# Norm scaling of the attention queries moved to GpSimd, with negated row maxima and unscaled exponentials

### Which function is being tuned?

```python
def l2norm(t):
    return t / jnp.clip(jnp.linalg.norm(t, axis=-1, keepdims=True), 1e-12)
...
q = l2norm(q) * qs
k = l2norm(k) * ksc
q, k = rotary_xpos(q, k)
...
bq = q.reshape(b, h, w, WINDOW, d) * QK_SCALE
...
sim = jnp.einsum('bhwid,bhwjd->bhwij', bq, bk)
sim = jnp.where(mask, -jnp.finfo(sim.dtype).max, sim)
attn = jax.nn.softmax(sim, axis=-1)
out = jnp.einsum('bhwij,bhwjd->bhwid', attn, bv)
```

### What does the change do?

Pool now scales the query rows as well as the key rows by the inverse norm (`scale_rows`, two operations where there was one), and it also puts the floor under the sums of squares, which DVE did. PE's turning of the query rows waits for the scaled rows rather than for the rotated ones. DVE's reduction writes the row maxima negated straight into the bias, and the operation that multiplied them by the inverse norm is gone. The exponentials no longer take a scale operand. Pool's write of the inverse norm no longer waits for the exponentials of two items back.

```diff
--- before.py
+++ after.py
@@ -314,7 +314,6 @@
         kT = [asb(f"kT{i}", [128, 4, SEQ]) for i in range(2)]
 
 
-        mx = [asb(f"mx{i}", [128, 4]) for i in range(2)]
         nb = [asb(f"nb{i}", [128, 4]) for i in range(2)]
         pr = [asb(f"pr{i}", [128, 4, 128]) for i in range(2)]
         pT = [asb(f"pT{i}", [128, 4, 128]) for i in range(2)]
@@ -335,11 +334,11 @@
 
         front, tb, sc, op = psum[0:2], psum[2:4], psum[4:6], psum[6:8]
         (ht_done, hl_done, qk_done, sqk_done, ss_done, ssm_done, lss_done, est_done, step_done, rn_done,
-         rot_done, add_done, kn_done, tq_done, tk_done, qT_done, kT_done, v_done, vs_done, s_done, mx_done,
+         rot_done, add_done, qn_done, kn_done, tq_done, tk_done, qT_done, kT_done, v_done, vs_done, s_done,
          nb_done, p_done, tp_done, pT_done, o_done, rd_done, on_done, to_done, oT_done, wo_done, xr_done,
          hs_done, ac_done, asq_done, avar_done, aln_done, arstd_done, ahn_done, ahf_done, hf_done, hfl_done) = [
              sem("a_" + n) for n in (
-                 "ht hl qk sqk ss ssm lss est step rn rot add kn tq tk qT kT v vs s mx nb p tp pT o rd on to oT "
+                 "ht hl qk sqk ss ssm lss est step rn rot add qn kn tq tk qT kT v vs s nb p tp pT o rd on to oT "
                  "wo xr hs ac asq avar aln arstd ahn ahf hf hfl").split()]
         (g_done, ge_done, mid_done_f, w2_done, xo_done, fo_done, fT_done, so_done) = [
             sem("f_" + n) for n in "g ge mid w2 xo fo fT so".split()]
@@ -500,8 +499,14 @@
                 pool.tensor_tensor(rot_a[t][:, c, :], rot_a[t][:, c, :], rot_b[t][:, c, :],
                                    ALU.add).then_inc(add_done, 1)
 
+            def floor_sums(e, t):
+
+                k = 2 * e + t
+                pool.wait_ge(ss_done, k + 1)
+                after(pool, step_done, 4 * (k - 2) + 2)
+                pool.tensor_scalar(ssm[t][:, :], ss[t][:, :], SUM_FLOOR, None, ALU.max).then_inc(ssm_done, 1)
+
             def newton(e, t):
-
 
                 k = 2 * e + t
                 pool.wait_ge(est_done, k + 1)
@@ -513,19 +518,20 @@
                                        ALU.add if n == 2 else ALU.mult).then_inc(step_done, 1)
                 pool.wait_ge(step_done, 4 * k + 4)
 
-                after(pool, p_done, 4 * (e - 2) + 2 * t + 2)
                 after(pool, kn_done, 2 * (e - 2) + t + 1)
                 pool.tensor_tensor(rn[e % 2][t][:, :], rn_est[t][:, :], rn_step[t][:, :],
                                    ALU.mult).then_inc(rn_done, 1)
 
-            def scale_key(e, t):
+            def scale_rows(e, t):
 
                 pool.wait_ge(add_done, 4 * e + 2 * t + 2)
                 pool.wait_ge(rn_done, 2 * e + t + 1)
-                k3 = rot_a[t][:, 1, :].rearrange("p (h d) -> p h d", h=HEADS)
-                pool.tensor_tensor(
-                    k3, k3, rn[e % 2][t][:, HEADS:].unsqueeze(2).broadcast_to([128, HEADS, DH]),
-                    ALU.mult).then_inc(kn_done, 1)
+                for c, scaled in enumerate((qn_done, kn_done)):
+                    rows = rot_a[t][:, c, :].rearrange("p (h d) -> p h d", h=HEADS)
+                    pool.tensor_tensor(
+                        rows, rows,
+                        rn[e % 2][t][:, c * HEADS:(c + 1) * HEADS].unsqueeze(2).broadcast_to([128, HEADS, DH]),
+                        ALU.mult).then_inc(scaled, 1)
 
             def norm_rest(e):
 
@@ -544,21 +550,24 @@
             shift_rest(1)
             add_rotated(0, 0, 0)
             add_rotated(0, 0, 1)
+            floor_sums(0, 0)
             newton(0, 0)
-            scale_key(0, 0)
+            scale_rows(0, 0)
             add_rotated(0, 1, 0)
             add_rotated(0, 1, 1)
             for b in SLOTS:
                 if has(b):
+                    floor_sums(b, 1)
                     newton(b, 1)
-                    scale_key(b, 1)
+                    scale_rows(b, 1)
                 if has(b + 2):
                     shift_rest(b + 2)
                 if has(b + 1):
                     add_rotated(b + 1, 0, 0)
                     add_rotated(b + 1, 0, 1)
+                    floor_sums(b + 1, 0)
                     newton(b + 1, 0)
-                    scale_key(b + 1, 0)
+                    scale_rows(b + 1, 0)
                     add_rotated(b + 1, 1, 0)
                     add_rotated(b + 1, 1, 1)
                 if b in LOW_PARTS:
@@ -780,9 +789,8 @@
                 act.wait_ge(nb_done, q + 1)
                 after(act, tp_done, q - 1)
                 for k in range(4):
-                    h = 2 * k + hp
                     last = act.activation(pr[hp][:, k, :], sc[hp][:, k * 128:(k + 1) * 128], ACT.Exp,
-                                          scale=rn[e % 2][t][:, h:h + 1], bias=nb[hp][:, k:k + 1])
+                                          bias=nb[hp][:, k:k + 1])
                 last.then_inc(p_done, 1)
 
             def keep_heads(e, t):
@@ -1089,22 +1097,14 @@
                 after(dve, ssm_done, k - 1)
                 dve.tensor_reduce(ss[t][:, :], sqk[t][:, :].rearrange("p (h d) -> p h d", d=DH),
                                   AX.X, ALU.add).then_inc(ss_done, 1)
-                dve.wait_ge(ss_done, k + 1)
-                after(dve, rn_done, k - 1)
-                dve.tensor_scalar(ssm[t][:, :], ss[t][:, :], SUM_FLOOR, None, ALU.max).then_inc(ssm_done, 1)
 
             def maxima(e, t, hp):
 
                 q = 4 * e + part(t, hp)
                 dve.wait_ge(s_done, q + 1)
-                after(dve, nb_done, q - 1)
-                dve.tensor_reduce(mx[hp][:, :], sc[hp][:, :].rearrange("p (k j) -> p k j", k=4),
-                                  AX.X, ALU.max).then_inc(mx_done, 1)
-                dve.wait_ge(mx_done, q + 1)
                 after(dve, p_done, q - 1)
-                dve.wait_ge(rn_done, 2 * e + t + 1)
-                dve.scalar_tensor_tensor(nb[hp][:, :], mx[hp][:, :], -1.0,
-                                         rn[e % 2][t][:, hp:HEADS:2], ALU.mult, ALU.mult).then_inc(nb_done, 1)
+                dve.tensor_reduce(nb[hp][:, :], sc[hp][:, :].rearrange("p (k j) -> p k j", k=4),
+                                  AX.X, ALU.max, negate=True).then_inc(nb_done, 1)
 
             def keep_probs(e, t, hp):
 
@@ -1498,7 +1498,7 @@
 
             def turn_query(e, t):
 
-                pe.wait_ge(add_done, 4 * e + 2 * t + 1)
+                pe.wait_ge(qn_done, 2 * e + t + 1)
 
                 after(pe, qT_done, 2 * e + t)
                 after(pe, pT_done, 4 * e - 2 + 2 * t)
```

### Where does the old version spend its time?

The page is one execution under the profiler, slowest core; times in us unless marked ns, Lnnn a source line. Parts: engine busy times, 40 slices in busy tenths (PEclk is TensorE's granted clock), DMA queues, the critical chain, the costliest instruction groups (busy, mean ns, idle before and its releaser), DMA issues.

```text
span 438.0 us, 5900 instructions; the slowest of 8 cores (433.9 to 438.0 us)
## 1 busy us (share of the span) xinstructions
PE 345.2 (79%) x1849; PEld 225.3 (51%) x1849; DVE 367.4 (84%) x537; ACT 259.2 (59%) x518; POOL 190.8 (44%) x219
## 2 busy tenths in 40 slices
PE   4845582885755877485889998999999999999965
PEld 2612230321212322132457876878787887887844
DVE  3569999999999999998667895897989898895742
ACT  2885553865343445241366582786877878796743
POOL 2032544467555545456427381552827164442000
PEclk9985876888685969877795995999999999999998
DMA  7660000000000000000000000000000000000000
GB/s 140 185 154 1 1 0 0 0 0 1 0 0 0 1 1 1 0 0 0 0 1 0 2 2 0 2 0 2 2 1 1 1 1 1 2 13 1 13 13 12
DMA packets 10189, 6.14 MB, mean 14 GB/s; under 512 B 4801, under 2 KB 9263, under 8 KB 10159
## 3 DMA queue, kind: packets, MB, share of 16 engines
q1 hardware_dynamic: 10015, 5.70, 5.3%
q0 software_dynamic: 144, 0.07, 0.2%
HBM read 5.31 MB, written 0.52 MB: 13 GB/s over the span
## 4 chain that ended last, share of the span: by engine, by line
DVE 33%; PE 26%; issue 23%; ACT 10%; SPq 6%; POOL 1%; DMA 0%; POOLq 0%; DVEq 0%; ACTq 0%
DVE hst L986 10%; PE bank L1457 9%; DVE hst L980 6%; SPq L400 5%; PE bank L1496 3%; ACT dA L585 3%; PE bank L1530 2%; DVE rot_b L1079 2%; PE bank L1641 2%; PE bank L1576 2%; DVE mx L1101 2%; DVE cv L949 2%; PE bank L1572 2%; ACT pr L784 2%; DVE ss L1090 1%
## 5 line engine op out<-in xcount | busy, mean ns | idle before, releaser
L455 POOL TENSOR_TENSOR hst<-hst,cs 128x1024 f32<-128x1024 f32 x32 | 77.1, 2408 | 80.3 <-DVE hst L986 76.0
L986 DVE TENSOR_TENSOR_SCAN hst<-dA,hst 128x1024 f32<-128x1024 f32 x32 | 105.1, 3285 | 1.1
L1412 PE MATMUL bank<-hst,ident 128*128 128x512 f32 x128 | 75.1, 718 | 10.2 <-DVE z L994 6.9
L585 ACT ACTIVATE dA<-delta,a_neg 128x510 f32<-128x510 f32 x64 | 42.5, 712 | 33.1 <-DVE hst L986 31.4
L1457 PE MATMUL bank<-wqkv,hT 128*128 128x512 f32 x144 | 52.6, 480 | 7.7 <-DVE rot_b L1079 7.2
L784 ACT ACTIVATE pr<-bank,nb,rn 128x128 f32<-128x128 f32 x128 | 48.5, 476 | 10.1 <-DVE nb L1106 10.0
L1412 PEld LDWEIGHTS bank<-hst,ident 128*128 128x128 f32 x128 | 29.4, 233 | 42.2 <-issue 27.3
L500 POOL TENSOR_TENSOR rot_a<-rot_a,rot_b 128x512 f32<-128x512 f32 x32 | 40.5, 1277 | 10.4 <-DVE rot_b L1079 9.8
L590 ACT ACTIVATE cs<-bank 128x512 f32<-128x512 f32 x32 | 19.0, 594 | 37.0 <-POOL hst L455 29.9
L980 DVE TENSOR_TENSOR hst<-du,bank 128x1024 f32<-128x1024 f32 x32 | 38.3, 1196 | 0.1
L1457 PEld LDWEIGHTS bank<-wqkv,hT 128*128 128x128 f32 x144 | 27.9, 210 | 16.2 <-issue 6.8
(11 more groups left out here) (170 smaller groups left out, 743.3 us busy)
## 6 DMA issues: line engine op xcount, KB each, us to landing
wqkv_whole<-in_wqkv SPq DMA_DIRECT2D x2, 768.0 KB, 8.5
w_whole<-in_w SPq DMA_DIRECT2D x2, 341.0 KB
wo<-in_wo SPq DMA_DIRECT2D x1, 512.0 KB
out<-so SPq DMA_DIRECT2D x4, 128.0 KB, 1.8
wmod<-in_wmod SPq DMA_DIRECT2D x1, 384.0 KB, 5.8
xin<-in_x SPq DMA_DIRECT2D x2, 128.0 KB, 3.1
w_in<-in_W_in SPq DMA_DIRECT2D x1, 256.0 KB, 6.3
xin<-in_x SPq DMA_DIRECT2D x1, 256.0 KB, 9.8
```

The source lines that it names most:

```text
L455: pool.tensor_tensor(tile, tile, cs[n % 2][:, :].unsqueeze(1).broadcast_to([128, HALVES, TOK]), ALU.mult).then_inc(hc_done, 1)
L585: last = act.activation(dA[r][:, k, :, 1:], seqs(delta[pair][:, k, :])[:, :, 1:], ACT.Exp, scale=a_neg[:, k, n:n + 1])
L986: dve.tensor_tensor_scan(flat, dA[r][:, :, :, :].rearrange("p k b s -> p (k b s)"), flat, 0.0, ALU.mult, ALU.add).then_inc(scan_done, 1)
L1412: last = pe.matmul(yp[k][:, :], ident[:, :], hst[n % RING][:, k, :], start=(n == 0), stop=(n == STATE - 1))
```

### How long did it take before?

| what | value |
|---|---|
| time, median of 3 runs | 440.57 us (438.87 to 443.22) |
| the profiled execution, slowest core | span 438.0 us |
| PE busy | 345.2 us (79%) |
| DVE busy | 367.4 us (84%) |
| ACT busy | 259.2 us (59%) |
| Pool busy | 190.8 us (44%) |
| `newton` of a second half starts on Pool at | 301.54, 326.75, 351.64, 376.51, 400.46 us |

### What did the forecast say?

The prediction took PE, busy at full clock, as the attention stage's limit: 2.4 + 0.3 - 0.6, about 2.1 us a beat, 14.7 us over seven beats, less about 1 us, gave 440.6 + 14 = 454 us, range 446 to 462.

### Faster or slower?

The edit cost 5.4% of the run time.

The changed kernel takes 464.65 us, median of 4 runs (463.71 to 467.4), against 441.22 us for the kernel before (4 runs): 1.054 times the time, 95% interval 1.050 to 1.058. It is slower by 23.4 us, the way that was forecast, but by two thirds more than the 14 us of the forecast.

The account below looks back on a forecast made before the run.

Parts of the forecast that it names:

- The hole: Second-half query turn on PE: waits for Pool's scaled query rows, starts 2.4 us later each beat, and nothing fills the gap.
- The strongest way to the other side: Attention stage: 2.6 us saved on DVE bring the refinement forward as much as the query waits; 439 us (within 1%: 0.09).
- the sum: Attention-stage beat: 2.4 + 0.3 - 0.6, about 2.1 us a beat, over seven beats 14.7 us.
- The first half: First half of each item: extra floor and scaling take about 1.3 us on Pool, mostly hidden by slack; 0.3 us counted.
- The gains: Attention-stage beat: lighter DVE gives at most 0.5 us, earlier exponentials a little; 0.6 us a beat taken off.
- further savings at the start and end: Start and end, outside the steady beats: DVE's savings show there, about 1 us off the total.

### Why the direction was right and the size was wrong

**The main cause.** PE's turning of the query rows in the second half of each item now waits for rows that Pool scales only after its refinement of the inverse norm. In the kernel before the turn stood 0.19 us behind the refinement's first step; now it stands 2.65 us behind it, and PE, whose list holds everything else behind the turn, has a hole of 2.1 to 3.3 us in each beat (the time from one item to the next, 24.8 us before) from the third item on. Adding that wait alone to the kernel before, with no other part of the change, took it from 441.41 to 462.84 us; the whole change brings it to 464.65. With the whole change but that wait (the query rows turned unscaled, Pool's work kept) the kernel took 442.36 us.

**The hole: right.** The prediction put it at 2.4 us a beat and said that nothing behind it on PE's list fills it. The trace after shows 2.29 us ahead of a typical turn, and 15.3 us over the stage (six holes of 2.1 to 3.3 us and one wait of 0.5), where PE's waits for rotated and scaled rows had been 1.4 us in all. The strongest way to the other side was that DVE's savings would pull the refinement forward by as much as the query waits. They didn't: ahead of that turn the floored sums of squares were there at 329.6 us and ACT took them up only at 336.1, behind its gelu rows, which waited for PE. The savings gave back about 1.0 us a beat: with the wait alone an undisturbed beat takes 27.4 us, with the whole change 26.4.

**The step that failed: the sum priced the hole at its own length, at full clock.** It read that PE ran at full clock, took the 2.4 us as the hole's whole cost, and came to 2.1 us a beat, 14 us in all. The hole can cost a second time. On the slowest core, behind four of the six holes, at once or within 2 us of their end, the granted clock fell from 1.00 to 0.50, that is from 2.4 to 1.2 GHz. Behind the one looked at most closely it stayed there for some 6 us, in which eight score products took 2.07 us for 1.16. With ten products of no use put into the hole, and every wait of the changed kernel kept, the clock stayed at 1.00 behind the turns and the time fell from 464.65 to 453.83 us. So the loss of 23.4 us splits into about 11.5 us that stays with the holes filled (453.83 against 442.36 us), 10.8 us that goes with them filled, and about 1 us for the rest, which can't be told from nothing.

Not all of the 10.8 us is shown to be the fall behind the holes. On the median core the filled holes took 5.8 us off (455.4 to 449.6 us, all cores of four runs each). The rest is that the changed kernel's slowest core stands further from the others, and in its trace 7.5 us of that distance was there before the first hole (its third item's second-half refinement started at 281.5 us, the median core's at 274.0): PE had the low clock up to about 252 us there, where the others had the full clock from 242 us at the latest. The ten products don't act in that part. Whether the slowest cores of the other runs lost time there too is open.

With the holes filled the kernel came within 0.2 us of the forecast of 454 us, and that is in part luck. At full clock a beat came to 1.5 us over the old one (26.4 against 24.9), not 2.1, while the start of the stage, where the prediction counted a gain, gave none.

The Trainium skill's page "TensorE: Matmul & The Clock Gate" (section "What's actually happening") says that the array has two states, 1.2 and 2.4 GHz, and that the chip sets them by how busy PE has been. The stretches of 0.50 and 1.00 agree. The warning of it was in the trace before: in the stretch of 260 to 280 us, where PE waited 1.3 us and then 0.5 us for its rows, the granted clock was 0.74, and the stretches from 280 to 420 us, without such holes, ran at 1.00.

```profile
260.00:280.00 20.00, 17.87 (x115) 14.77 (x114) 13.72 (x27) 10.47 (x20) 6.77 (x9) 0.74 0.00 0
280.00:300.00 20.00, 19.31 (x167) 15.96 (x167) 18.07 (x39) 15.79 (x36) 9.25 (x13) 1.00 0.01 2
```

**The clock is not lost in each beat, nor alike on each core.** On the slowest core of the changed kernel the beats were 26.4, 28.9, 29.4, 26.4 and 28.3 us; 26.4 is also what the filled hole gives in three of its five beats. Over all eight cores the clock fell behind 27 of the 48 holes (it was under 1.00 in the 8 us behind them), three or four of six on each core: behind none of the first ones, behind all of the last. With the wait alone it fell behind 16 of 48, four of six on the slowest core and one or two on the others. Cores ended at 451.6 to 465.6 us where they had ended at 433.9 to 438.0, and the metric takes the slowest.

**The first half: right that it costs next to nothing.** The prediction gave 0.3 us a beat. With the wait put on both halves of the kernel before it took 461.12 us, with the second half alone 462.84. Pool's added work in that half didn't show either: with all of it kept and the turn early the kernel took 442.36 us.

**The gains: too low in the beat, and missing at the start.** The prediction allowed 0.6 us a beat for lighter DVE and earlier exponentials. With all but the late turn an undisturbed beat takes 23.9 us where it took 24.9. A part of what was taken off and not counted is ACT's: an exponential takes 387 ns without its scale operand and 476 with it, 11.3 us of ACT's time over 124 of them. How much of the 1.0 us is due to it and how much to DVE was not separated. The Trainium skill's page "ScalarE: Activation LUTs" (section "What ACT_TABLE_LOAD costs") puts about 93 ns on each pointer operand of an activation; the 89 ns here agree. But the prediction counted 1 us of further savings at the start and end, and there is none. Without the late turn the kernel took 442.36 against 441.41 us, though its beats were shorter: on its slowest core one step ahead of them, from the second item's second-half refinement to the third item's first-half one, took 18.5 us where it had taken 12.4, with the granted clock at 0.72 from 240 to 260 us where it had been 0.99. What keeps the clock low longer there stays open.

### What carries over to other kernels?

When a change moves a producer ahead of an in-order consumer, compare the moment at which the new operand is ready with the moment at which the old trace starts the consumer; the gap comes in whole if nothing behind it can go first (2.4 us by the old trace, 2.5 us a beat measured with the wait alone at full clock). On an engine that ran at full clock, add a second term to each new hole of this size, the slower work behind it, with a chance that is below one: here the clock fell behind 27 of 48 holes, and filling them took 5.8 us off the median core and 10.8 us off the slowest. Before a value is folded into an operand to save work on an engine that is not the limit, see whether the later use (here the softmax bias, which needed the inverse norm only after PE had turned and multiplied) was what kept its chain off the critical path.

### What did the runs show of the hardware that was not expected?

- A hole of about 2.3 us in an otherwise full PE list often brings the granted clock from 1.00 to 0.50, at once or within 2 us after PE is busy again: behind 27 of 48 holes in the changed kernel, and behind 16 of 48 with the wait alone. The same hole is also passed without a fall, so what one hole costs varies by beat and by core: 1.5 us a beat where the clock held in the changed kernel, and up to 5.9 us with the wait alone where it fell.
- At the start of the stage the clock stayed at 0.50 up to about 252 us on one core of the changed kernel and up to 250 to 252 us on three with the early turn, and on the others to 243 us at most. The step that holds this took 17.7 to 18.5 us on those four cores and 13.0 to 13.6 us on the others. No run shows why.
- Ten products of no use, 128x512 in bf16 and 2.33 us together, in each of these holes kept the clock at 1.00 behind them and made the kernel 10.8 us faster.
- One scale operand fewer took 89 ns off a 128x128 activation of 476 ns.
- The small floor operation on 128x16 took 242 ns on Pool and did so steadily (234 to 264). On DVE it averaged 404 ns between 260 and 420 us, but seven of the eleven took 0.17 to 0.18 us and four took 0.80 to 0.81. Why some are long was not tried.
